# Gathering the first seven tiles from the raw input, with the normalising pass run beside them, in a graph layer with a gated feed-forward

**Profiler page.** The page is one execution under the profiler, slowest core; times in us unless marked ns, Lnnn a source line. Parts: engine busy times, 40 slices in busy tenths (PEclk is TensorE's granted clock), DMA queues, the critical chain, the costliest instruction groups (busy, mean ns, idle before and its releaser), DMA issues.

```text
span 2222.3 us, 47831 instructions
## 1 busy us (share of the span) xinstructions
PE 1888.7 (85%) x13211; PEld 1775.1 (80%) x13211; DVE 1244.2 (56%) x5840; ACT 620.1 (28%) x2088; POOL 1593.0 (72%) x1671
## 2 busy tenths in 40 slices
PE   0198988988998998898898888889889898898897
PEld 0098888888887888888888888888888888788887
DVE  7535555655556555565555655555555555555654
ACT  6502222222222222222222222222222222222223
POOL 0477777777777777777777777777777777777771
PEclk9999899888889889888888998988888889988888
DMA  9644444444444444444444444444444444444441
GB/s 358 241 115 120 126 125 119 126 122 123 125 118 125 119 125 125 119 125 118 125 125 118 125 119 126 125 118 125 119 126 125 118 125 119 125 126 118 125 119 46
DMA packets 126843, 287.47 MB, mean 129 GB/s; under 512 B 31808, under 2 KB 69568, under 8 KB 126688
## 3 DMA queue, kind: packets, MB, share of 16 engines
q0 software_dynamic: 79728, 217.82, 34.3%
q1 hardware_dynamic: 45072, 56.48, 7.8%
q10 hardware_dynamic: 2016, 12.85, 1.4%
HBM read 261.33 MB, written 25.69 MB: 129 GB/s over the span
## 4 chain that ended last, share of the span: by engine, by line
POOL 64%; issue 23%; PE 7%; ACT 2%; DVE 2%; POOLq 1%; DMA 1%; ACTq 0%; DVEq 0%
POOL rows L273 64%; PE p_agg L394 4%; ACT agg L339 2%; POOLq L230 1%; PE p_C L521 1%; DVE agg L936 0%; DMA rows<-xn,idx 0%; PE p_B L515 0%; PE p_A L666 0%; PE p_F L440 0%; PE p_E L563 0%; DVE sel L386 0%; PE p_A L663 0%; ACTq L343 0%; DVE cst L312 0%
## 5 line engine op out<-in xcount | busy, mean ns | idle before, releaser
L273 POOL DMA_INDIRECT rows<-xn,idx x1661 | 1590.7, 958 | 584.5 <-issue 501.4
L394 PEld LDWEIGHTS p_agg<-sel,rows 128*128 128x128 f32 x6644 | 870.2, 213 | 259.8 <-issue 116.6
L394 PE MATMUL p_agg<-sel,rows 128*128 128x64 f32 x6644 | 895.4, 298 | 209.6 <-DMA rows<-xn,idx 99.9
L386 DVE TENSOR_SCALAR sel<-iota_f,relc,wc 128x64 f32<-128x64 f32 x1661 | 410.3, 336 | 17.8 <-issue 0.2
L672 DVE TENSOR_TENSOR y<-p_A,agg 128x256 f32<-128x256 f32 x98 | 41.6, 425 | 330.4 <-PE p_A L666 330.4
L521 PE MATMUL p_C<-xn2T,wpk 128*128 128x128 f32 x1568 | 218.7, 300 | 0.0
L521 PEld LDWEIGHTS p_C<-xn2T,wpk 128*128 128x128 f32 x1568 | 211.2, 216 | 0.0
L529 DVE TENSOR_TENSOR glog<-p_B,wpk 128x4 f32<-128x4 f32 x98 | 15.9, 162 | 333.7 <-PE p_B L515 333.7
L538 ACT ACTIVATE gex<-glog,gmax 128x4 f32<-128x4 f32 x98 | 29.1, 297 | 519.3 <-DVE gmax L533 519.3
L550 ACT ACTIVATE e1T<-p_C,wpk 128x128 f32<-128x128 f32 x392 | 111.7, 368 | 65.7 <-PE p_C L521 65.7
L515 PE MATMUL p_B<-xn2T,wpk 128*128 128x128 f32 x784 | 127.7, 313 | 0.0
(11 more groups left out here) (103 smaller groups left out, 2026.5 us busy)
## 6 DMA issues: line engine op xcount, KB each, us to landing
rows<-xn,idx POOLq DMA_INDIRECT x1661
agg<-in_x SPq DMA_DIRECT2D x14, 896.0 KB, 8.0
xn<-agg ACTq DMA_DIRECT2D x14, 896.0 KB, 8.2
xnt<-xn SPq DMA_DIRECT2D x98, 128.0 KB
xt<-in_x SPq DMA_DIRECT2D x98, 128.0 KB
out<-y SPq DMA_DIRECT2D x98, 128.0 KB
wpk<-in_packed SPq DMA_DIRECT2D x1, 2315.0 KB, 13.0
src_i<-in_src SPq DMA_DIRECT2D x1, 833.0 KB, 11.9
```

The costliest lines, as they stand in the source:

```text
L273: nc.gpsimd.indirect_dma_start(rows[:, st.par, k, :], None, xn, bass.IndirectOffsetOnAxis(idx[:, st.par, k:k + 1], 0)).then_inc(rows_lande ...
L386: last = nc.vector.tensor_scalar(sel[:, g, k - K0[g], :], iota_f[:], relc[:, k:k + 1], wc[:, k:k + 1], ALU.is_equal, ALU.mult)
L394: last = nc.tensor.matmul(bank_[:, c * WIN:(c + 1) * WIN], rows[:, st.par, K0[g] + k, c * P:(c + 1) * P], sel[:, g, k, :], start=(k == 0), ...
```

**Timings so far.**

| | before |
|---|---|
| time, median of 3 runs | 2225.89 us |
| lowest and highest | 2224.95, 2226.03 us |
| profiled execution, its own time | 2224.19 us |
| its span | 2222.3 us |
| granted TensorE clock, mean | 0.895 |
| POOL busy | 1593.0 us, 72% |
| PE busy | 1888.7 us, 85% |
| DVE busy | 1244.2 us, 56% |
| ACT busy | 620.1 us, 28% |
| DMA engines, mean over the span | 129 GB/s |

**Computes.**

```
x = x + gnn(layernorm(x))        # layernorm: (x - mean) / sqrt(var + 1e-5), per row
x = x + ffn(layernorm(x))

gnn(v):  msgs = edge_weight[:, None] * v[src]
         agg  = segment_sum(msgs, dst)
         h    = (1 + eps) * v + agg
         return relu(h @ w1 + b1) @ w2 + b2

ffn(v):  shared = 3-layer MLP 256 -> 256 -> 128 -> 256
         experts = 4 MLPs 256 -> 128 -> 64 -> 256; gates = softmax(v @ gW + gb)
         top 2 gates, softmax over them, weighted sum of those experts + shared
```

**Change tried.** The gathers of tiles 0 to 6 (groups 0 to 20) read x instead of `xn`, and start when a first part of the source table has landed. The inverse deviation of each gathered row is computed from the gathered row itself and multiplied into its edge weight. No mean is subtracted in the graph part any more: w1 is centred instead, by taking the mean over its rows away from every column (one PE product with a matrix of 1/256 and a subtraction on DVE). The 14 chunks now go through a ring of four buffers at the far end of `agg`, two before the slots and twelve in the slots of tiles 0 to 5; a batch joins the rows of a chunk with those of a group, so that the small operations are shared. The rest of `agg` is zeroed at the start, the ring's part in the slots of tiles 6 and 7. The gathers of tile 7 wait for all stores. Four pairs of tiles instead of one are unrolled in the gather loop, and the first eight tiles read the tables without copies.

```diff
-PEEL = 3
-MAX_CHUNK = 8
+PEEL = 4
+RAW = 7
+R = 7
+RING = 4
+FIRST = 2
...
-        xs = agg[:].rearrange("p k n -> p (k n)")[:, 0:T * D].rearrange("p (r d) -> p r d", d=D)
+        ring = agg[:, 0, NEAR:NPAD].rearrange("p (s r d) -> p s r d", s=RING, d=D)
...
+            static = isinstance(J, int) and J < 2 * PEEL * GROUPS
+            if not static:
+                wait(pool, idx_ready, J + 1 - 2 * PEEL * GROUPS)
             wait(pool, rows_used, J - 2 * GROUPS + 1)
             pool.sem_inc(rows_turn, 1)
+            table = x if static and st.n < RAW else xn
             for k in range(K0[g], K0[g] + st.tiles(g)):
+                at = src_i[:, st.n * KT + k:st.n * KT + k + 1] if static else idx[:, st.par, k:k + 1]
                 nc.gpsimd.indirect_dma_start(
-                    rows[:, st.par, k, :], None, xn,
-                    bass.IndirectOffsetOnAxis(idx[:, st.par, k:k + 1], 0)).then_inc(rows_landed[b], 16)
+                    rows[:, st.par, k, :], None, table, bass.IndirectOffsetOnAxis(at, 0)).then_inc(rows_landed[b], 16)
 
         def moments(dve, st6_, work, nmean, v, steps, first):
 
...
+        def ring_uses(s):
+            return 16 * len(range(s, CHUNKS, RING))
+
+        def all_stored(eng):
+            for s in range(RING):
+                eng.wait_ge(xn_stored[s], ring_uses(s))
+
+        def chunk_of(a, c):
+            return a.rearrange("(c r p) d -> p c r d", p=P, r=R)[:, c]
+
+        def load_chunk(eng, c):
+
+            wait(eng, xn_stored[c % RING], 16 * (c // RING))
+            eng.dma_start(ring[:, c % RING], chunk_of(x, c)).then_inc(chunk_landed[c % RING], 16)
+
+        class Batch:
+
+
+            def __init__(self, n, chunk, group, chunks_before):
+                self.n, self.chunk, self.group, self.chunks_before = n, chunk, group, chunks_before
+                if group is not None:
+                    self.st, self.g = Step(group // GROUPS // 2, group // GROUPS % 2), group % GROUPS
+                self.cols = slice(R if chunk is None else 0, R if group is None else R + KG[self.g])
+
+        def chunk_in(n):
+
+            j = n - FIRST
+            c = n if j < 0 else FIRST + 2 * (j // GROUPS) + j % GROUPS
+            return c if (j < 0 or j % GROUPS < 2) and c < CHUNKS else None
+
+        def batch(n):
+
+            if not 0 <= n < FIRST + RAWG:
+                return None
+            before_ = sum(chunk_in(i) is not None for i in range(n - 1))
+            return Batch(n, chunk_in(n), n - FIRST if n >= FIRST else None, before_)
+
+        def general_batch(n):
+
+            return Batch(n, n if n < CHUNKS else None, n - CHUNKS if n >= CHUNKS else None, min(max(n - 1, 0), CHUNKS))
+
+        def batch_bn(dve, b, first, last):
+
+            for n in range(b.cols.start + first, min(b.cols.start + last, b.cols.stop)):
+                if n < R:
+                    dve.wait_ge(chunk_landed[b.chunk % RING], 16 * (b.chunk // RING + 1))
+                    row = ring[:, b.chunk % RING, n, :]
+                else:
+                    dve.wait_ge(rows_landed[b.st.group(b.g)[1]], b.st.landed(b.g))
+                    row = rows[:, b.st.par, K0[b.g] + n - R, :]
+                bn = nc.vector.bn_stats(bst6[:, n, :], row)
...
+        def newton_product(dve, b):
+            dve.wait_ge(b_newton, 3 * b.n + 1)
+            nc.vector.tensor_tensor(bnewt[:, 1, b.cols], bnewt[:, 0, b.cols], bvar[:, b.cols], ALU.mult
+                                    ).then_inc(b_newton, 1)
+
+        def newton_inverse(dve, b):
+            dve.wait_ge(b_newton, 3 * b.n + 2)
+            wait(dve, normed, b.chunks_before)
+            nc.vector.scalar_tensor_tensor(out=binv[:, b.n % 2, b.cols], in0=bnewt[:, 1, b.cols], scalar=1.5,
+                                           in1=binv0[:, b.cols], op0=ALU.add, op1=ALU.mult).then_inc(b_newton, 1)
+
+        def scaled_weights(dve, b):
+
+            at = b.st.n * KT + K0[b.g]
+            dve.wait_ge(b_newton, 3 * b.n + 3)
+            dve.wait_ge(wts_landed, 16 * 4)
+            nc.vector.tensor_tensor(wsc[:, b.group % 2, 0:KG[b.g]], wts[:, at:at + KG[b.g]],
+                                    binv[:, b.n % 2, R:R + KG[b.g]], ALU.mult).then_inc(wsc_ready, 1)
+
...
+        def raw_part(dve, n):
+
+            new, old = batch(n), batch(n - 1)
+            group = old is not None and old.group is not None
+
+            def bn(first, last):
+                if new:
+                    batch_bn(dve, new, first, last)
+
             dve.sem_inc(stats_turn, 1)
+            bn(0, 2)
+            if old:
+                newton_square(dve, old)
+            bn(2, 3)
+            if old:
+                newton_product(dve, old)
+            bn(3, 4)
+            if old:
+                newton_inverse(dve, old)
+            bn(4, 5)
+            if group:
+                scaled_weights(dve, old)
+            bn(5, BATCH)
+            if group:
+                select_begin(dve, old.st, old.g)
+            if new:
+                moments_first(dve, new)
+            if group:
+                select(dve, old.st, old.g, 0, 1)
+            if new:
+                moments_second(dve, new)
+            if group:
+                select(dve, old.st, old.g, 1, 2)
+            if new:
+                moments_third(dve, new)
+            if group:
+                select(dve, old.st, old.g, 2, KG[old.g])
+
+        def batch_alone(dve, b):
+
+            batch_bn(dve, b, 0, BATCH)
+            moments_first(dve, b)
+            moments_second(dve, b)
+            moments_third(dve, b)
+            newton_alone(dve, b)
+
+        def newton_alone(dve, b):
+
+            newton_square(dve, b)
+            newton_product(dve, b)
...
+        def batch_inv0(act, b):
+
+            act.wait_ge(b_stats, b.n + 1)
+            wait(act, b_inv0, b.n)
+            nc.scalar.activation(blog[:, b.cols], bvar[:, b.cols], ACT.Ln).then_inc(b_log, 1)
+            act.wait_ge(b_log, b.n + 1)
+            nc.scalar.activation(binv0[:, b.cols], blog[:, b.cols], ACT.Exp, scale=-0.5).then_inc(b_inv0, 1)
+
+        def chunk_norm(act, b):
+
+            c = b.chunk
+            act.wait_ge(b_newton, 3 * b.n + 3)
             for r in range(R):
-                last = nc.vector.bn_stats(cst6[:, r, :], xs[:, bass.ds(c.n * R + r, 1), :].rearrange("p r d -> p (r d)"))
-            last.then_inc(c_bn, 1)
...
+                row = ring[:, c % RING, r, :]
+                last = nc.scalar.activation(row, row, ACT.Identity, bias=zero[:], scale=binv[:, b.n % 2, r:r + 1])
             last.then_inc(normed, 1)
-            act.wait_ge(normed, c.n + 1)
-            nc.scalar.dma_start(xn.rearrange("(p r) d -> p r d", p=P)[:, chunk_rows(c), :], xs[:, chunk_rows(c), :]
-                                ).then_inc(xn_stored, 16)
-
-        def all_chunks(eng, first, second):
-
-            first(eng, Step(0, 0))
-            first(eng, Step(0, 1))
-            second(eng, Step(0, 0))
-            with eng.Fori(1, CHUNKS // 2) as i:
-                for par in range(2):
-                    first(eng, Step(i, par))
-                    second(eng, Step(i, par).back(1))
-            second(eng, Step(CHUNKS // 2 - 1, 1))
+            act.wait_ge(normed, c + 1)
+            nc.scalar.dma_start(chunk_of(xn, c), ring[:, c % RING]).then_inc(xn_stored[c % RING], 16)
+            if c >= 1 and c + RING - 1 < CHUNKS:
+                load_chunk(act, c + RING - 1)
+
...
+        def zero_far(act, n):
+
+            half, part = n // GROUPS, n % GROUPS
+            lo = NEAR + part * PIECE
+            hi = NPAD if part == GROUPS - 1 else lo + PIECE
+            if n == 0:
+                all_stored(act)
+            nc.scalar.copy(agg[:, half, lo:hi], zero[:].to_broadcast([P, hi - lo])).then_inc(far_zeroed, 1)
+
...
+        def centre_pe(pe):
+
+            pe.wait_ge(weights_landed, 16 * 9)
+            pe.wait_ge(mean_ready, 1)
+            for c in range(KD):
+                last = nc.tensor.matmul(l2_out, y[:, 0, 0:P], w1[:, c, :], start=(c == 0), stop=(c == KD - 1))
+            last.then_inc(w1_mean, 1)
+
+        def centre_dve(dve):
+
+            dve.wait_ge(w1_mean, 1)
+            for c in range(KD):
+                last = nc.vector.tensor_tensor(w1[:, c, :], w1[:, c, :], l2_out, ALU.subtract)
+            e0 = COLS["eps"][0]
+            last = nc.vector.tensor_scalar(eps1[:], wpk[:, e0:e0 + 1], 1.0, None, ALU.add)
+            last.then_inc(w1_ready, 1)
+            dve.wait_ge(w1_ready, 1)
...
+            if isinstance(J, int) and J < RAWG:
+                dve.wait_ge(wsc_ready, J + 1)
+
+        def edge_weight_of(st, g, k):
+            J, b = st.group(g)
+            if not direct(J):
+                return wc[:, k:k + 1]
+            if J < RAWG:
+                return wsc[:, J % 2, k - K0[g]:k - K0[g] + 1]
+            return wts[:, J // GROUPS * KT + k:J // GROUPS * KT + k + 1]
+
...
-            pair(0)
-            with eng.Fori(1, T // 2 - 1) as i:
```

(186 more changed lines are left out.)

55 lines of the change are left out of this document (28 added, 27 removed).

**After the run.** The edit saved 1.7% of the run time.

The changed kernel takes 2186.7 us, the median of four runs (2183.76 to 2190.81), against 2225.42 us before; the ratio is 0.9832, with a 95% interval of 0.981 to 0.9854. The point of the forecast, 2184 us, is 2.7 us off, and the range holds the time. The profiled execution of the changed kernel is its fastest, 2183.76 us.

The account below looks back on a forecast made before the run. POOL's gathers were taken to bound the kernel; group 26 starting at 238 us instead of 276 wins 38 us, with overlapping waits 42 us, off 2225.42 us. Forecast 2184 us, range 2156 to 2209 us.

Parts of the forecast that it names:

- That the gathers bound the kernel: Gather stream on POOL: 1.258 us per gather, so POOL never waits long and sets the kernel's time.
- the 78 us for the wait ahead of the first: Before the first gather: 81.92 us wait less about 4 us for the source table to land, at most 78 us won.
- 44.9 forecast unchanged: After the last gather: the end follows it by 44.9 us, which the change leaves alone.
- That DVE's added work and ACT's scaling lengthen the slots: Raw-stage slots: statistics and small operations bring DVE to 8.7 us; ACT's seven scalings of 3.55 us precede its node work.
- 10.8 us for each of the ten slots with chunks and node work: Raw-stage slots with chunks and node work behind them: ten at 10.8 us each, 108 us.
- That DVE waits for ACT's node work: Raw-stage slots: ACT's scalings stand in order ahead of its node work, for which DVE waits; no separate size given.
- the one from the slots to the gathers: Opening slots: PE starts at 40 us, uses group 20 at 238 us, and group 26 starts then instead of at 276 us.
- some 4 us, from 38 to 42: Start of the gathers: a little more than the 38 us won where waits overlap, making 42 us.
- The DMA engines carried chunks and gathers together: DMA engines, full at 377 GB/s while chunks passed: spread over 180 us they should carry chunks and gathers together.
- The strongest way to the other side: Slots serialise DVE, ACT and DVE at 13 us each, to 313 us; kernel 2263 us; slower given 0.09.

**Why the prediction was right, and where a step of it failed.**

A slot is the work of all engines for one group of five or six gathered columns, and a gather waits until PE has used the group six back.

The main cause: POOL's 1,661 gathers at 1.25 us each bound this kernel, so the time follows their start less their interruptions. In the changed kernel the first gather starts at 3.63 us instead of 81.92, and a 7.6 us interruption of the opening is gone. Of these 86 us, 48.7 are given back as waits of POOL between 67 and 223 us: 29.3 us for groups that PE had not used yet, 12.8 us for the last stores of the normalising pass, and 6.6 us for a copy of indices that DVE makes in a slot. All three hang on the pace of the slots: a slot of the raw stage, in which statistics and scaling are added, takes 11.3 us from 136 to 170 us where POOL needs 7.1 us for a group. With one statistic per slot instead of up to thirteen and one of seven blocks of a chunk scaled, all transfers kept, the kernel took 2135.9 us instead of 2186.7, the wait for the stores fell to 1.4 us, and POOL waited less than 5 us beyond its 0.3 us a gather: the 50.8 us are the price of the statistics and the scaling inside the slots. What is left of the 86 us is 37.2 us, the last gather starts 37.6 us earlier, and the kernel takes 2225.4 - 2186.7 = 38.7 us less.

- That the gathers bound the kernel held, and so did the 78 us for the wait ahead of the first: it starts 78.3 us earlier. As a ceiling of what the change can win, 78 us was too low, as it left out the long gather of the opening: with the statistics and the scaling nearly gone the kernel took 2135.9 us, a ratio of 0.9611 to the kernel before, 86.6 us. The last gather is followed by 42.2 us, against 44.9 forecast unchanged; in the profiles of the edited kernels it was 42 to 48 us, so this part varies by a few us that the change does not explain.
- That DVE's added work and ACT's scaling lengthen the slots held. The forecast said 10.8 us for each of the ten slots with chunks and node work; PE's first matmuls of these groups and of the group behind them stand at 87.58 and 194.08 us, 10.7 us a slot. That DVE waits for ACT's node work, which the forecast took from rows of the opening that do not show it, was seen in the changed kernel: 2.13 us for the inverse deviation at 156.91 us. Each load is on the path: 9.4 us came off the kernel with six sevenths of the chunk statistics left out, 9.5 us with six sevenths of the scaling, 15.1 us with two statistics of gathered rows a group instead of five or six. The Trainium skill, in "TensorE: Matmul & The Clock Gate", section "Architectural detail: the array is 16× 32×32, not 1× 128×128", calls ACT and DVE strictly first in, first out; the traces agree, ACT's small node operations starting only at 156.44 us, when its scaling from 152.40 us was over, though DVE had their input ready at 154.8 us.
- The step that failed is the one from the slots to the gathers. The forecast let PE start at 40 us, had group 20 used at 238 us, and took that as the start of group 26, whose gathers need the buffer of group 20. PE started at 34.95 us and had used group 20 at 227.9 us, 10 us earlier: 5 us by the start, and 5 us by the slots, of which the last five took 6.8 us each instead of 8.5 and the first three 9.2 us instead of 7.3. Yet group 26 started at 237.84 us, almost as forecast. What held POOL was something the forecast had not seen: from group 24 on the gathers read indices that DVE copies, in slot 19 at 221.77 us, nine microseconds after the buffer was free. With the copies made in slot 12, group 26 started 2.7 us after PE had used group 20 instead of 10 us after, at 232.85 us, the last gather 6.9 us earlier, and the kernel took 2181.3 us; the 2.7 us that stay go back to the wait for the stores ahead of group 21, from which POOL ran on almost without a stop. Two errors of about 10 us met, so that the time agrees is partly luck.
- The forecast added some 4 us, from 38 to 42, for waits that overlap, and no row stood behind them. The runs do not show them: group 26 started 275.16 - 237.84 = 37.3 us earlier, and the last gather 37.6 us.
- The forecast did not count the wait for the last stores, 13.05 us, the longest of all. In this kernel that cost nothing: with the wait moved two groups on, the kernel took 2188.7 us, because POOL waited ahead of the following groups instead, and group 24 started no earlier. It holds only beside the late copies of the indices.
- The DMA engines carried chunks and gathers together, as forecast: with the statistics and the scaling nearly gone they moved 374 GB/s from 40 to 80 us and POOL lost next to nothing. The loads were a limit of another kind: with six sevenths of the chunk statistics left out, DVE waited 5.52 us at 47 us and 3.40 us at 74 us for chunks to land, and the nine early chunks gave back 2.2 us of 18.
- The strongest way to the other side, slots of 13 us and 2263 us, did not come: it needed DVE and ACT to take turns in every slot at 13 us each, and the 21 slots took 227.9 - 34.95 = 193 us, 9.2 us each. The middle slot of each tile has no scaling in it.

Left open in part: what PE's granted clock costs, 0.77 on average from 100 to 200 us against 1.00 before. Two kernels with the same statistics and scaling in their slots were granted 0.70 there: the one in which POOL waits for the stores later, and the one with the early copies. PE was busy 78.9 and 78.3 us of the 100 instead of 70.0, yet nine slots, from group 8 to group 17, took 99.7 and 100.0 us instead of 99.2. So this much lower clock costs the slots under 1 us in 99; what a clock of 1.00 would give was not measured. The kernel in which POOL ran freely, with the statistics and the scaling nearly gone, had 0.83 from 120 to 160 us, and the changed kernel 0.72.

**What to carry to other kernels.**

Where one engine's fixed stream bounds the kernel, work taken from ahead of it is worth its full length only if what moves beside the stream fits into the slots of the engines that use it: compare the slot, with all its in-order waits, with the producer's pace, here 11.3 us against 7.1 us. Removing one of several loads that share a slot returned only a part of it here (0.39 of the chunk statistics, 0.58 of the rows' own), and removing the longest wait can return nothing, as long as a later gate stays; look for the last gate, which here was a copy of 0.17 us queued behind the work and the waits of a slot. When a wait is put down to an engine that had finished long before, look in the program for what else the instruction needs.

**What the runs showed that was not expected.**

- In the opening of the kernel before, one gather took 8.56 us, from 87.08 to 95.64 us, while its neighbours took 0.95 us. The only weight load of 2315 KB was issued at 82.31 us and took 13.0 us to land, so it ended at about the same time. In the changed kernel this load is cut into nine pieces and no gather of the opening takes over 1.11 us. That the one long load caused it is a reading of two traces, and no run tested it. The zeroing of half of `agg` on DVE, from 83.64 to 94.20 us, ran beside it too, as the loads of the edge tables did. Two gathers took 0.95 and 0.94 us inside the zeroing, at 84.59 and 85.84 us, which speaks against it and does not rule it out.
- The Trainium skill, in "GPSIMD Engine Reference", section "8. Key points", warns of contention between POOL and DVE operations with two SBUF inputs or in a 2-port mode. In the changed kernel nothing of it is seen: with DVE busy 69.3 of 100 us from 100 to 200 us the gathers kept their 0.95 us. That is a weak test, because DVE's longest work there, the statistics, reads one row block at a time, and no run set a long operation with two SBUF inputs beside the gathers.
